# Two mixer tiles per pass, and each pair's second record written by VectorE, in a kernel that runs a graph layer, an attention mixer and routed experts

**Trace summary.** The page is one execution under the profiler, slowest core; times in us unless marked ns, Lnnn a source line. Parts: engine busy times, 40 slices in busy tenths (PEclk is TensorE's granted clock), DMA queues, the critical chain, the costliest instruction groups (busy, mean ns, idle before and its releaser), DMA issues. The chain is left out here.

```text
span 3709.3 us, 60117 instructions
## 1 busy us (share of the span) xinstructions
PE 2915.3 (79%) x12386; PEld 1781.7 (48%) x12387; DVE 2130.8 (57%) x6969; ACT 1965.0 (53%) x4779; POOL 2002.2 (54%) x1957
## 2 busy tenths in 40 slices
PE   1887777777777777777688889888888786599997
PEld 1775555555555554555333333333333385366665
DVE  4997333343333343333688888898888686232322
ACT  6443554445544455544577777777777524222222
POOL 4443555555555555555577777777777523432321
PEclk9998888888988898888899999999999875699998
DMA  6443222222222222222455656565565614212220
GB/s 180 154 152 120 95 89 89 90 89 89 90 90 86 92 90 89 89 90 84 150 193 189 201 192 203 194 197 191 190 202 195 131 50 152 72 58 91 74 82 8
DMA packets 232858, 460.11 MB, mean 124 GB/s; under 512 B 54374, under 2 KB 147450, under 8 KB 232552
## 3 DMA queue, kind: packets, MB, share of 16 engines
q0 software_dynamic: 88240, 239.90, 19.8%
q1 hardware_dynamic: 142966, 218.69, 18.1%
q10 hardware_dynamic: 1600, 0.92, 0.1%
HBM read 290.90 MB, written 175.17 MB: 126 GB/s over the span
## 5 line engine op out<-in xcount | busy, mean ns | idle before, releaser
L765 POOL DMA_INDIRECT rec<-e_rec,e_place x784 | 757.6, 966 | 675.2 <-ACT e_rec L801 517.0
L1129 PE MATMUL s_pO<-s_msg,s_eq 128*128 128x512 f32 x1664 | 911.1, 630 | 153.6 <-DVE s_msg L1100 131.1
L1006 POOL DMA_INDIRECT s_y<-ytab,s_w x832 | 883.0, 1061 | 265.3 <-issue 236.2
L1051 ACT COPY sums<-s_pO x832 | 482.5, 580 | 293.7 <-PE s_pO L1129 274.3
L800 ACT ACTIVATE e_rec<-e_pW,e_shb 128x128 f32<-128x128 f32 x784 | 245.2, 364 | 661.4 <-PE e_pW L906 652.8
L1129 PEld LDWEIGHTS s_pO<-s_msg,s_eq 128*128 128x128 f32 x1664 | 298.2, 195 | 553.3 <-issue 538.7
L1090 DVE TENSOR_TENSOR s_ev<-s_y,s_w 128x384 f32<-128x384 f32 x416 | 229.1, 551 | 165.9 <-DMA s_y<-ytab,s_w 147.3
L1125 PE MATMUL s_pO<-s_zero_b 128*128 128x512 bf16 x832 | 321.8, 387 | 0.0
L906 PE MATMUL e_pW<-e_fc,e_h 64*128 64x256 f32 x1568 | 299.7, 462 | 0.2 <-ACT e_rec L801 0.2
L1197 PE MATMUL m_pM<-m_x,w 128*128 128x128 f32 x784 | 191.4, 389 | 131.8 <-ACT m_mT L1315 78.3
L1032 ACT ACTIVATE s_eq<-iota,s_w 128x128 f32<-128x128 f32 x832 | 288.1, 396 | 11.6 <-DMA s_w<-rec 11.6
(11 more groups left out here) (308 smaller groups left out, 5252.4 us busy)
## 6 DMA issues: line engine op xcount, KB each, us to landing
s_w<-rec SPq DMA_DIRECT2D x208, 528.0 KB
s_y<-ytab,s_w POOLq DMA_INDIRECT x832
rec<-n_zer SPq DMA_DIRECT2D x99, 132.0 KB, 1.7
rec<-e_rec,e_place POOLq DMA_INDIRECT x784, 2.4
buf<-e_zeros SPq DMA_DIRECT2D x48, 172.0 KB, 2.1
x_w<-in_L_ffn_w SPq DMA_DIRECT2D x16, 512.0 KB, 5.3
x_w<-in_L_ffn_w SPq DMA_DIRECT2D x8, 1024.0 KB, 7.3
x_xb<-buf SPq DMA_DIRECT2D x8, 952.0 KB
```

Of the source, the lines that this page charges most:

```text
L765: pool.indirect_dma_start(k.rec, bass.IndirectOffsetOnAxis(ap=place[:, j, g:g + 1], axis=0), rec[:, j, g, :], None).then_inc(sent[j].sem, 16)
L1006: pool.indirect_dma_start(y[:, s_, :], None, k.ytab, bass.IndirectOffsetOnAxis(ap=w[:, c_, q, D + 1:D + 2].bitcast(I32), axis=0)).then_inc ...
L1051: nc.scalar.copy(k.sums[:, bass.ds(to, CNT)], pO[:, bass.ds(at, CNT)]).then_inc(kept.sem, 1)
L1129: nc.tensor.matmul(pO[:, bass.ds(at[q], CNT)], eq[:, m % 4, g % 2, :], msg[:, m % 4, g % 2, 0:8, :].rearrange("p a c -> p (a c)"), start=F ...
```

**Starting point.**

| what | value |
|---|---|
| median of 3 runs | 3691.01 us (3688.82 to 3756.14) |
| profiled execution: its time, its span | 3711.05 us, 3709.3 us |
| TensorE busy | 2915.3 us, 79% of the span |
| VectorE busy | 2130.8 us, 57% |
| ScalarE busy | 1965.0 us, 53% |
| GpSimd busy | 2002.2 us, 54% |
| record stores (L765) | 784 of 966 ns, with 675.2 us idle before them |

**Reference program.**

```python
h = silu(edge_attr @ fc_w1 * (1.0 / np.sqrt(float(NUM_BASIS))))
h = silu(h @ fc_w2 * (1.0 / np.sqrt(64.0)))
w = h @ fc_w3 * (1.0 / np.sqrt(64.0))
wA, wB, wC, wD = jnp.split(w, 4, axis=1)        # wA, wC are used times sh0
deg = segment_sum(ones, src, num_segments=N)

Q, K = elu(x @ Wq) + 1.0, elu(x @ Wk) + 1.0      # the mixer; KV, K.sum computed earlier
Z = 1.0 / (einsum('nlhd,nhd->nlh', Q, K.sum(axis=1)) + ATT_EPS)
msg = einsum('nlhd,nhdv,nlh->nlhv', Q, KV, Z) * L
msg = layernorm(msg.reshape(N, L, C) @ Wm, g1, b1)
h = relu(concatenate([x, msg], axis=-1) @ W1) @ W2
mix = x + layernorm(h, g2, b2)
```

**Change tried.** The mixer's hidden layer and output projection now run once for a pair of tiles, over two blocks: in the even block the four parts of the hidden layer stand at duos 1, 3, 5 and 6 with both tiles in one matmul, and in the odd block the projections stand at duos 1 and 3. The transposes go to the bank of prep, and the result is added in the next even block; four more turns of the mixer's steps without edges end the stage. ScalarE writes only the first record of each duo, and VectorE the second, with a semaphore of its own that both TensorE and GpSimd wait for. VectorE makes the codes of the degrees in half blocks, one block ahead, by four wide comparisons instead of 32 small ones. The diff, cut to its core (of the mixer's class, from the lines on its banks on, only what stands after the change):

```diff
-        node, bin_ = sb("node", [P, 4, P], BF16), sb("bin", [P, 4, BINS], BF16)
+        node, bin_ = sb("node", [P, 2, G, P], BF16), sb("bin", [P, 2, G, BINS], BF16)
...
-        mix = Mix(k, c)
+        mix = Mix(k, c, pH)
+        FIRST = 4
...
-            body(0, 0, 0, 0, True)
-            with eng.Fori(0, (NB - 3) // 2) as i:
+            for b in range(FIRST):
+                body(b, b % 2, b // 2, False, dict(pair=b // 2 - 1, turn=b >= 1, mlp=b >= 2, done=False))
+            with eng.Fori(0, (NB - 3 - FIRST) // 2) as i:
                 for j in range(2):
-                    body(i * 2 + (j + 1), (j + 1) % 2, i + j, i + 1, False)
-            body(NB - 2, 1, (NB - 3) // 2, (NB - 1) // 2, False)
-            body(NB - 1, 0, (NB - 1) // 2, None, False)
+                    body(i * 2 + (j + FIRST), j, i + FIRST // 2, False, dict(pair=i + (FIRST // 2 - 1)))
+            for b in range(NB - 3, NB):
+                body(b, b % 2, b // 2, b == NB - 1, dict(pair=b // 2 - 1))
+
+        def mix_tail(eng, step):
+
+            for b in range(NB, NB + 4):
+                seq = dict(seq=min(b, NB + 1)) if step != mix.pe else {}
+                for d in range(DUOS):
+                    step(eng, b, b % 2, d, b // 2 - 1, attend=False, turn=b == NB, mlp=b < NB + 3, done=b % 2 == 0, **seq)
...
                         wait(pool, rec_ready, duo_of(b, d))
+                        wait(pool, odd_ready, duo_of(b, d))
...
                     wait(act, w_done, n)
-                    for u in range(2):
-                        nc.scalar.activation(rec[:, j, 2 * d + u, 0:P], pW[d % 2][:, u, 0:P], ACT.Copy, scale=shb[:, j, 2 * d + u, 0:1])
-                    nc.scalar.copy(rec[:, j, 2 * d:2 * d + 2, P:D], pW[d % 2][:, :, P:D]).then_inc(rec_ready.sem, 1)
-
-                def body(b, j, own, turn, first):
+                    nc.scalar.activation(rec[:, j, 2 * d, 0:P], pW[d % 2][:, 0, 0:P], ACT.Copy, scale=shb[:, j, 2 * d, 0:1])
+                    nc.scalar.copy(rec[:, j, 2 * d, P:D], pW[d % 2][:, 0, P:D]).then_inc(rec_ready.sem, 1)
...
-                def codes(b, j, d):
-                    n = duo_of(b, d)
-                    dve.wait_ge(counted.sem, counted.of(n - 2))
-                    for u in range(2):
-                        g, s = 2 * d + u, (2 * d + u) % 4
-                        nc.vector.tensor_scalar(node[:, s, :], iota_b[:, :], keyb[:, j, g, 0:1], None, ALU.is_equal)
-                        m = nc.vector.tensor_scalar(bin_[:, s, :], iota_b[:, 0:BINS], keyb[:, j, g, 1:2], None, ALU.is_equal)
+                def codes(b, j, h):
+
+                    if not (isinstance(b, int) and b < 2):
+                        wait(dve, counted, duo_of(b - 2, 4 * h + 3))
+                    g = slice(h * G // 2, (h + 1) * G // 2)
+                    for to, wide, f in ((node, P, 0), (bin_, BINS, 1)):
+                        m = nc.vector.tensor_tensor(to[:, j, g, :], iota_b[:, 0:wide].unsqueeze(1).to_broadcast([P, G // 2, wide]),
+                                                    keyb[:, j, g, f:f + 1].to_broadcast([P, G // 2, wide]), ALU.is_equal)
                     m.then_inc(coded.sem, 1)
+
+                def scaled(b, j, d):
+
+                    wait(dve, w_done, duo_of(b, d))
+                    nc.vector.tensor_scalar(rec[:, j, 2 * d + 1, 0:P], pW[d % 2][:, 1, 0:P], shb[:, j, 2 * d + 1, 0:1], None, ALU.mult)
+                    nc.vector.tensor_copy(rec[:, j, 2 * d + 1, P:D], pW[d % 2][:, 1, P:D]).then_inc(odd_ready.sem, 1)
...
+                for h in range(2):
+                    codes(0, 0, h)
+                wait(dve, marked, 0)
+                for d in range(AHEAD):
+                    scaled(0, 0, d)
+
+                def body(b, j, own, last, mixing):
                     for d in range(DUOS):
-                        codes(b, j, d)
-                        if turn is not None and d == 3:
+                        if not last or d + AHEAD < DUOS:
+                            scaled(*duo_ahead(b, j, d))
+                        if not last and d == 3:
                             mark(b + 1, 1 - j, own + j)
+                        if not last and d in (4, 6):
+                            codes(b + 1, 1 - j, d // 2 - 2)
                         if d == 5 and not (isinstance(b, int) and b + 2 >= NB):
                             wait(dve, attr_turned, b)
                             fetch_attr(b + 2, j)
-                        mix.dve(dve, b, j, d, first)
+                        mix.dve(dve, b, j, d, **mixing)
...
                     pe.wait_ge(rec_ready.sem, rec_ready.of(n - 2))
+                    pe.wait_ge(odd_ready.sem, odd_ready.of(n - 2))
...
-                    wait(pe, coded, duo_of(b, d))
-                    for s in (2 * d % 4, 2 * d % 4 + 1):
-                        m = nc.tensor.matmul(pD[:, 0:BINS], node[:, s, :], bin_[:, s, :], start=False, stop=True, skip_group_check=True)
+                    if d % 4 == 0:
+                        wait(pe, coded, b * 2 + d // 4)
+                    for g in (2 * d, 2 * d + 1):
+                        m = nc.tensor.matmul(pD[:, 0:BINS], node[:, j, g, :], bin_[:, j, g, :], start=False, stop=True, skip_group_check=True)
...
+        self.pM = c.enter_context(nc.psum_tensor("m_pM", [P, 512], F32))
+        self.pP = c.enter_context(nc.psum_tensor("m_pP", [P, 512], F32))
+        self.pT = turn_bank
...
+        def hidden(m_):
+            if m_ in (0, 2):
+                pe.wait_ge(self.hid_ready.sem, self.hid_ready.of(pair * 2 + m_ // 2 - 1))
+            at = (m_ % 2) * 2 * P
             for ch in range(4):
+                x = (self.x if ch < 2 else self.mT)[:, ch % 2].rearrange("p a b -> p (a b)")
+                m = nc.tensor.matmul(self.pP[:, at:at + 2 * P], self.w1[:, ch, m_ * P:(m_ + 1) * P], x, start=ch == 0, stop=ch == 3)
+            if m_ % 2:
+                m.then_inc(self.hidden.sem, 1)
+
+        if attend and d == 0:
+            wait(pe, self.q_in, n)
+            pe.wait_ge(self.normed.sem, self.normed.of(n - 1))
+            for w, at in ((k.KS, 0), (k.KV, D)):
+                for ch in range(2):
+                    m = nc.tensor.matmul(self.pM[:, at + ch * P:at + (ch + 1) * P], w[:, ch, :], self.q[:, ch * P:(ch + 1) * P],
+                                         start=True, stop=True)
+            m.then_inc(self.attended.sem, 1)
+        elif attend and d == 2:
             wait(pe, self.msg_T, n)
             for ch in range(2):
+                m = nc.tensor.matmul(self.pM[:, 0:D], self.msgT[:, ch, :], self.wm[:, ch, :], start=ch == 0, stop=ch == 1)
             m.then_inc(self.projected.sem, 1)
+        elif attend and d == 7:
             wait(pe, self.normed, n)
+            if pre is not None:
+                wait(pe, *pre)
             for ch in range(2):
+                m = nc.tensor.transpose(self.pT[:, ch * P:(ch + 1) * P], self.mn[:, ch * P:(ch + 1) * P], k.ident[:, :])
             m.then_inc(self.turned.sem, 1)
+        if not mlp:
+            return
+        if not odd and d in (1, 3, 5, 6):
+            if d == 1:
+                wait(pe, self.turned_ready, min(n - 1, k.NT - 1) if isinstance(n, int) else n - 1)
+                wait(pe, self.x_in, pair)
+                pe.wait_ge(self.mlp_kept.sem, self.mlp_kept.of(pair - 1))
+            hidden((1, 3, 5, 6).index(d))
+        elif odd and d in (1, 3):
+            h = d // 2
+            if h == 0:
+                wait(pe, self.hid_ready, pair * 2 + 1)
+            for ch in range(4):
+                m = nc.tensor.matmul(self.pP[:, h * D:(h + 1) * D], self.hid[:, ch, h * P:(h + 1) * P], self.w2[:, ch, :], start=ch == 0, stop=ch == 3)
+            if h == 1:
+                m.then_inc(self.mlp_out.sem, 1)
...
+        if turn and d == 0:
+
+            wait(act, self.turned, n - 1)
             for ch in range(2):
+                m = nc.scalar.activation(self.mT[:, ch, 0 if odd else 1, :], self.pT[:, ch * P:(ch + 1) * P], ACT.Identity,
                                          scale=self.g1[:, ch:ch + 1], bias=self.b1[:, ch:ch + 1])
             m.then_inc(self.turned_ready.sem, 1)
+        elif mlp and not odd and d in (4, 7):
+            h = d // 4 - (1 if d == 4 else 0)
+            wait(act, self.hidden, pair * 2 + h)
+            nc.scalar.activation(self.hid[:, 2 * h:2 * h + 2, :].rearrange("p a b -> p (a b)"), self.pP[:, :], ACT.Relu).then_inc(self.hid_ready.sem, 1)
+        if d == 4 and (attend or out):
+            wait(act, self.var_eps, seq)
+            nc.scalar.activation(self.sd[:, which], self.ve[:, which], ACT.Sqrt).then_inc(self.sqrt.sem, 1)
+        elif d == 3 and out:
+            wait(act, self.mlp_out, pair)
+            nc.scalar.copy(self.mlp[:, :, :].rearrange("p a b -> p (a b)"), self.pP[:, :]).then_inc(self.mlp_kept.sem, 1)
```

(171 more changed lines are left out.)

41 lines of the change are left out of this document (19 added, 22 removed).

**Outcome.** Change in run time: -8.2%.

The changed kernel takes 3389.44 us, the median of 4 runs (3381.47 to 3403.7); beside it the kernel before took 3696.05 us, the median of 4. The ratio is 0.9181, with a 95% interval of 0.9146 to 0.9216: the time is 8.2% shorter. It is taken over fast runs alone, without one slow run of the kernel before at 3756.14 us.

The account below looks back on a forecast made before the run. TensorE's in-order queue, with GpSimd's stores close: 28.8 - 5.0 - 3.1 = 20.7 us a block, taken as 22.6 because both limits won't be met at once; 304 us saved over 49 blocks, less 14: 3400 us, range 3310 to 3520.

Parts of the forecast that it names:

- The waits: TensorE's idle time in the records stage: about 5.0 of 7.6 us a block go, 2.6 us for the silu stay.
- The width of the hidden layer: Mixer's hidden layer on TensorE: 16 matmuls of 256 columns replace 32 of 128, 7.1 to 4.0 us a block, 3.1 less.
- TensorE's work: TensorE's busy time in a block of the records stage: 3.1 us less, from the hidden layer run for two tiles.
- The block: Time of one block of edges with its mixer tile, records stage: from 28.8 to 22.6 us, 6.2 us less.
- two limits: TensorE at 20.7 us a block and GpSimd's stores, both near 20.7, not met at once; 22.6 us taken.
- GpSimd's floor: GpSimd's 16 record stores a block with their issue gaps: between 18.7 and 21.1 us, as high as TensorE's remaining time.
- the bound of 6.8 us: VectorE's 16 added writes a block: under 6.8 us together beside 11.2 us busy, so they still fit.
- strongest way to a slower kernel: VectorE frees half of every bank late, stalling TensorE: three 3 us stalls, 29.7 us a block, 3750 us; slower given 0.06.
- The tail: Mixer's longer end after the last block of edges: some 14 us added to the kernel's time.

**Why the prediction was right, and which of its terms was not.**

The main cause of the gain is the mixer's chain, which no longer stops TensorE. In the old queue normalise, transpose, hidden layer, relu and projection stood close behind each other, and TensorE, which works in order, waited at every step; the change lays the steps over two blocks with other work between them. The new mixer alone, with ScalarE writing all records and small comparisons, took 0.924 of the time before, and the whole change 0.918. The other two parts, the split of the records and the wide comparisons, took 1.015 without the new mixer. The codes were made a block ahead in all three, which was not tried apart; before the change none of TensorE's waits of note was for them.

- **The waits.** The prediction had 5.0 of TensorE's 7.6 us of idle time a block, the waits for the mixer's chain, go, and 2.6 us, the wait for the silu behind ScalarE's table load, stay. Measured: 4.7 us went and 2.9 us stayed, 2.7 of them for the silu. Right, and the largest term.
- **The width of the hidden layer.** The prediction took 3.1 us a block off for 16 matmuls of 256 columns in place of 32 of 128. This term failed: with the 128 columns put back at the new places the kernel took 3441.93 us, 0.9 points or some 0.7 us a block more (1.0 us from first to last store in the profiled execution), and the layer's work rose by only 1.1 to 1.3 us. The step that was wrong is its price for the old matmuls. It took their time from the kernel before, where the median was 421 ns at 1.2 GHz, and the new ones at 0.25 us each, a price at 2.4 GHz (that of the projection's matmuls, whose median of 379 ns is also their shortest). At the new place the old matmuls have a median of 275 ns. So some 0.9 to 1.3 us of the 3.1 came with the new place and not with the width, and 0.8 to 0.9 us was too low a price for the new matmuls, which take 4.8 us a block, not 4.0: their median is 379 ns too, but some took up to 776 ns.
- **TensorE's work.** Its busy time fell by 1.4 us a block, not by 3.1. The layer itself fell from 7.1 to 4.8 us, but other matmuls got longer: the second radial layer, which stands behind the wait for the silu, from 2.4 to 2.8 us a block, and the attention sums from 1.1 to 1.4 us.
- **The clock.** It was no term of the sum. It rose from 0.86 to 0.92 in this stretch, and not by fewer waits alone: with the waits gone but the layer at 128 columns it was 0.86, as before, and the kernel took 0.927 of the time before. So most of the gain came without a higher mean clock.
- **The block.** 22.6 us were forecast and 22.7 measured, which is partly luck. TensorE's own part was 20.7 us in the sum and is 19.8 + 2.9 = 22.7 us; the 1.9 us that the prediction added because two limits would not be met together happened to cover the 1.7 us by which TensorE's work fell less than forecast and the 0.3 us of its waits that stayed.
- **GpSimd's floor.** Forecast at 18.7 to 21.1 us a block, measured at 180.2 us in the 8.81 blocks of the stretch from 800 to 1000 us, 20.5 us each. It was close behind TensorE: with the table load taken out (the square root replaced by a copy) a block lost only 0.9 to 1.4 us, and the stores with their gaps then filled 95% of the time. Of the 2.7 us for which TensorE waits for the silu 2.1 stayed, as ScalarE then waited for VectorE, and VectorE 33.4 of 200 us for stores to land.
- **VectorE.** The 16 new writes take 25.0 + 20.2 us in the 8.81 blocks of the stretch, 5.1 us a block, under the bound of 6.8 us. The prediction's strongest way to a slower kernel, three stalls of 3 us a block where TensorE waits for VectorE to free a bank, did not come: none of TensorE's waits of note is for VectorE. GpSimd does wait for VectorE's records, 17.8 us in 200 or 2.0 us a block.
- **The split of the records.** The prediction gave it no gain. It brings 0.6 points with small comparisons and 1.4 with wide ones, 28.8 and 36.8 us of the time from first to last store. With the old mixer it and the wide comparisons came with the loss of 1.5%, and there TensorE's granted clock was 0.73.
- **The tail.** 14 us were allowed for the mixer's four extra turns. From the last store to the next stage's first instruction GpSimd sat idle for 14.47 us before and 20.00 us after, 5.5 us more.

By subtraction of the 0.9 points for the width, and the clock that rose with it, some 6.7 of the mixer's 7.6 points are left for the spread chain. How these divide between the waits that went and the new places of the matmuls was not tried apart.

**What to carry to other kernels.**

Where an engine works in order and a serial chain of several engines runs through its queue, count the idle time that each step of the chain ends, and lay the steps apart with independent work between them, before making any single step faster. A duration read behind a wait may be one at the lower clock: price old and new form of a matmul at the same level, or part of the clock is counted as the gain of the form. Look at the second limit too: here the stores stood at 90% of the block, so taking out the table load, behind which TensorE waited 2.7 us a block, gave only 0.9 to 1.4 us.

**What the runs showed of the hardware.**

**A wide comparison on VectorE holds GpSimd's stores.** The changed kernel in the timeline, all engines, 943 to 946 us:

```profile
943.30 1.22 DVE L866 TENSOR_TENSOR e_node<-e_iota_b,e_keyb 128x1024 bf16<-128x1024 bf16 x1
943.44 1.90 POOL L784 DMA_INDIRECT rec<-e_rec,e_place  x1 [0.30 <-DVE e_rec L874]
...
944.43 0.56 DVE L866 TENSOR_TENSOR e_bin<-e_iota_b,e_keyb 128x392 bf16<-128x392 bf16 x1
...
945.65 0.96 POOL L784 DMA_INDIRECT rec<-e_rec,e_place  x1 [0.30 <-DVE e_rec L874]
```

The store that starts beside the two comparisons ends 0.35 us after the second of them (945.34 and 944.99 us), and takes 1.90 us instead of 0.96. Other stores show the same: from 500 to 1400 us the 126 stores that met a comparison of 1024 elements took 1.15 us on the mean and up to 1.96, the 508 others 0.97; with 32 small comparisons, which take their key as a scalar operand, the mean was 963 ns. The Trainium skill, "SBUF — State Buffer", section "Who interferes with whom", states that a VectorE instruction with two SBUF inputs contends with a GpSimd instruction that reads SBUF, and infers that it leaves the making of descriptors, the list of a DMA's single transfers, alone. This trace agrees with the first, as a store has its row numbers in an SBUF tile (e_place) and took 1.90 us beside the comparison. Whether the inference holds here the trace does not show, since a store that is held may be held where it reads its row numbers.

**Two table loads and the square root between them take 2.8 us.** The changed kernel in the timeline around the square root:

```profile
937.52 1.28 ACT L1348 ACT_TABLE_LOAD   x1
...
938.81 0.20 ACT L1348 ACTIVATE m_sd<-m_ve 128x3 f32<-128x3 f32 x1
939.04 1.28 ACT L798 ACT_TABLE_LOAD   x1
...
940.33 0.60 ACT L798 ACTIVATE e_h<-e_pH 128x512 f32<-128x512 f32 x1
```

From the first load to the silu it is 2.81 us, for two loads and the square root. The Trainium skill, "ScalarE: Activation LUTs", section "What ACT_TABLE_LOAD costs", gives about 1283 ns for a load, as here, and about 1380 ns of drain more for every switch; this trace shows no such drain, the second load beginning 0.03 us after the square root ends.
